# Attention output turned into channel order through DRAM instead of on TensorE

### What does this kernel compute?

```python
h = layernorm(x)
q, k, v = (h @ W.T + bias for W, bias in ((Wq, bq), (Wk, bk), (Wv, bv)))  # 16 heads of 8 channels
scores = einsum('bqhd,bkhd->bhqk', q, k) * attn_scale
scores = where(mask, -inf, scores)            # a mask of causal kind, the same for all
out = einsum('bhqk,bkhd->bqhd', softmax(scores), v).reshape(B, T, C)
x = x + layernorm(out @ Wo.T + bo)
...                                           # then x + layernorm(experts(layernorm(x)))
```

### What does the change do?

The attention output of each head group is written to DRAM as it lies and read back in two parts: the sums of all heads as a 128x64 tile, which one reciprocal inverts, and the 8 rows of each head as a 128x512 tile in channel order. The inverted sums are written to DRAM and read back with each head's row repeated 8 times, and one product makes the normalised output in channel order. The value bias is multiplied with the output weights once at the start and added to the row of the output bias.

```diff
-USES = ["xT", "otr0", "otr1", "otr2", "q", "otr3", "k", "onT", "oproj", "v", "xfT", "logits"]
+USES = ["xT", "q", "k", "oproj", "v", "xfT", "logits"]
...
+        o_kept = nc.dram_tensor("o_kept", [G * HG, VW, T], F32, kind="Internal").ap()
+        inv_kept = nc.dram_tensor("inv_kept", [H, T], F32, kind="Internal").ap()
...
         @block.sync
...
+            def write_o(b, g):
+                sp.wait_ge(o_evacuated, b * G + (g + 1))
+                carry_wait()
+                if g == 0 and not (isinstance(b, int) and b == 0):
+                    sp.wait_ge(o_in, 16 * b)
+                    carry_wait()
+                sp.dma_start(o_kept[HG * g:HG * (g + 1), :, :], o_raw[:, g, :]).then_inc(o_written[g], 16)
+
+            def turn_o(b):
+                for g in range(G):
+                    sp.wait_ge(o_written[g], 16 * b + 17)
+                    carry_wait()
+                sp.wait_ge(o_scaled, b + 1)
+                carry_wait()
+                sp.dma_start(sums[:, :], o_kept[:, D, :]).then_inc(sums_in, 16)
+                sp.dma_start(oT_in[:, :], o_kept[:, 0:D, :]).then_inc(o_in, 16)
+                sp.wait_ge(sums_inverted, b + 1)
+                carry_wait()
+                sp.dma_start(inv_kept.rearrange("h (c q) -> (h c) q", c=D), sums_inv[:, :]).then_inc(inv_written, 16)
+                sp.wait_ge(inv_written, 16 * b + 17)
+                carry_wait()
+                sp.dma_start(inv_in, inv_kept.unsqueeze(1).broadcast_to([H, D, T])).then_inc(inv_read, 16)
...
             with sp.Fori(1, B - 1) as b:
                 for g in range(G):
+                    write_o(*((b, g - 1) if g else (b - 1, G - 1)))
+                    if g == 0:
+                        turn_o(b - 1)
                     place_group(b + 1, g)
                 save_xf(b - 1, use_number(b, "xfT"))
...
         @block.tensor
-            def o_transposes(b, t, number):
...
-                    if g == 1 and tail:
-                        o_transposes(b - 1, 2, use("otr2"))
                     if g == 2 and tail:
+                        pe.wait_ge(o_scaled, b + 1)
                         project_tokens(use("oproj"), 3, oT)
...
-                    if g == 0 and tail:
-                        o_transposes(b - 1, 0, use("otr0"))
-                    if g == 1 and tail:
-                        transpose_tiles(use("onT"), on)
...
             project_tokens(use_number(None, "v"), 2, xnT)
+            pe.wait_ge(bv_spread, 1)
+            nc.tensor.matmul(ps_b[1][:, 0:C], spare[:, 1, 0:P], wa[:, 3, :], start=True, stop=True
+                             ).then_inc(bv_projected, 1)
...
                 if (b, p) == (0, 8):
+                    pe.wait_ge(cT_ready, 2)
+                    pe.wait_ge(o_scaled, B + 1)
                     project_tokens(use_number(B, "oproj"), 3, oT)
...
         @block.scalar
-            def evacuate_onT(number):
...
             def evacuate_o(b, g):
                 act.wait_ge(pv_done, (b * G + g) * NT + NT)
+                act.wait_ge(o_written[g], 16 * b + 1)
                 nc.scalar.activation(o_raw[:, g, :], ps_o[:, :], ACT.Identity).then_inc(o_evacuated, 1)
...
         @block.vector
-            def normalise_o(b, t, number):
...
+            def invert_sums(b):
+                dve.wait_ge(sums_in, 16 * b + 16)
+                dve.wait_ge(inv_written, 16 * b + 1)
+                nc.vector.reciprocal(sums_inv[:, :], sums[:, :]).then_inc(sums_inverted, 1)
+
+            def scale_o(b):
+                dve.wait_ge(o_in, 16 * b + 16)
+                dve.wait_ge(inv_read, 16 * b + 16)
+                nc.vector.tensor_tensor(oT[:, :], oT_in[:, :], inv_in, ALU.mult).then_inc(o_scaled, 1)
...
                         if m == 1:
                             if g == 1 and stage:
                                 split_qk_lo(b + 1, use("q"), 0)
+                            if g == 1 and tail:
+                                invert_sums(b - 1)
...
                         if m == 5:
-                            if g == 0 and tail:
-                                normalise_o(b - 1, 1, use("otr1"))
+                            if g == 1 and tail:
+                                scale_o(b - 1)
...
+            nc.vector.tensor_tensor(row[:, 0:C], ps_b[1][:, 0:C], row[:, 0:C], ALU.add).then_inc(row_ready, 1)
...
-                if (b, p) in ((0, 0), (0, 1), (0, 3), (0, 4)):
-                    t = ((0, 0), (0, 1), (0, 3), (0, 4)).index((b, p))
-                    normalise_o(LAST, t, use_number(B, f"otr{t}"))
+                if (b, p) == (0, 2):
+                    invert_sums(LAST)
+                if (b, p) == (0, 6):
+                    scale_o(LAST)
```

More of the change, by code:

```diff
@@ L69, in exp_bank @@
     return v % 2 if v < SHIFT_PLACE else (v + 1) % 2
-USES = ["xT", "otr0", "otr1", "otr2", "q", "otr3", "k", "onT", "oproj", "v", "xfT", "logits"]
-TAIL = ("otr0", "otr1", "otr2", "otr3", "onT", "oproj", "xfT", "logits")
+USES = ["xT", "q", "k", "oproj", "v", "xfT", "logits"]
+TAIL = ("oproj", "xfT", "logits")
 STAGE = ("xT", "q", "k", "v")
@@ L188, in block_kernel @@
         o_raw = sb("o_raw", [P, G, T])
-        rsum = sb("rsum", [P, NT, H])
+        sums = sb("sums", [P, H * T // P])
+        sums_inv = sb("sums_inv", [P, H * T // P])
+        oT_in = sb("oT_in", [P, T])
+        o_kept = nc.dram_tensor("o_kept", [G * HG, VW, T], F32, kind="Internal").ap()
+        inv_kept = nc.dram_tensor("inv_kept", [H, T], F32, kind="Internal").ap()
         oT = sb("oT", [P, T])
@@ L202, in block_kernel @@
         after = sb("after", [P, 5, T])
-        on, att, attn_n, xf = (after[:, i, :].rearrange("p (t c) -> p t c", t=NT) for i in range(4))
+        inv_in = after[:, 0, :]
+        att, attn_n, xf = (after[:, i, :].rearrange("p (t c) -> p t c", t=NT) for i in range(1, 4))
         gexp = after[:, 4, :].rearrange("p (b t e) -> p b t e", b=B, t=NT)
@@ L257, in block_kernel @@
         xn_ready, attn_normed, x2_ready, xf_ready = sem("xn_ready"), sem("attn_normed"), sem("x2_ready"), sem("xf_ready")
+        o_written = [sem(f"o_written{g}") for g in range(G)]
+        o_in, sums_in, inv_written, inv_read = sem("o_in"), sem("sums_in"), sem("inv_written"), sem("inv_read")
         sums_inverted, logit_max, gate_exp = sem("sums_inverted"), sem("logit_max"), sem("gate_exp")
+        o_scaled, bv_spread, bv_projected, row_ready = (
+            sem("o_scaled"), sem("bv_spread"), sem("bv_projected"), sem("row_ready"))
         logits_shifted = sem("logits_shifted")
@@ L269, in block_kernel @@
         xf_in = [sem("xf_in0"), sem("xf_in1")]
-        wait_carrier = [sem("wait_carrier_dve"), sem("wait_carrier_pool")]
+        wait_carrier = [sem("wait_carrier_dve"), sem("wait_carrier_pool"), sem("wait_carrier_sp")]
         out_ready, stored = sem("out_ready"), sem("stored")
@@ L302, in _ @@
             sp.sem_inc(stored, 1)
+            for g in range(G):
+                sp.sem_inc(o_written[g], 1)
+            sp.sem_inc(o_scaled, 1)
+            sp.sem_inc(inv_written, 1)
             sp.dma_start(xall[:, 0:NT, :], x_dram[:, 0:NT, :]).then_inc(x_first, 16)
@@ L343, in _, with carry_wait @@
                 place_group(0, g)
+            def carry_wait():
+                sp.sem_inc(wait_carrier[2], 1)
+            def write_o(b, g):
[6 more added lines that the diff above has]
+            def turn_o(b):
+                for g in range(G):
+                    sp.wait_ge(o_written[g], 16 * b + 17)
[10 more added lines that the diff above has]
+                sp.dma_start(inv_in, inv_kept.unsqueeze(1).broadcast_to([H, D, T])).then_inc(inv_read, 16)
             def save_xf(b, number):
@@ L362, in _ @@
             for g in range(G):
+                if g:
+                    write_o(0, g - 1)
                 place_group(1, g)
@@ L370, in _ @@
             load_xf(1, 1)
+            write_o(B - 2, G - 1)
+            turn_o(B - 2)
+            for g in range(G - 1):
+                write_o(LAST, g)
             save_xf(B - 2, use_number(LAST, "xfT"))
+            write_o(LAST, G - 1)
+            turn_o(LAST)
             load_xf(2, 0)
@@ L544, in iteration @@
                     scores_ahead(2)
-                    if g == 1 and tail:
-                        o_transposes(b - 1, 3, use("otr3"))
                     scores_T(b, g, 4)
@@ L572, in iteration @@
                     scores_T(b, g, 9)
-                    if g == 0 and tail:
-                        o_transposes(b - 1, 1, use("otr1"))
                     scores_T(b, g, 10)
@@ L593, in _ @@
                 scores(0, 1, u)
+            pe.wait_ge(row_ready, 1)
             shift_rows(0, 0)
@@ L678, in last_misc_before_c @@
             def last_misc_before_c(b):
-                return {0: use_number(LAST, "logits"), 1: use_number(B, "otr1"), 2: use_number(B, "oproj"),
+                return {0: use_number(LAST, "logits"), 1: use_number(LAST, "logits"), 2: use_number(B, "oproj"),
                         3: use_number(B, "logits")}[b]
```

(21 more changed lines are left out.)

### What did one profiled run look like?

How to read it: one execution, slowest core, us unless ns; L and a number is a source line. 1 busy time by engine, 2 the same in 40 slices (tenths; PEclk the granted TensorE clock), 3 DMA queues, 4 the chain that set the end, 5 groups by cost and what they waited for, 6 DMA issues and landing times.

```text
span 647.5 us, 12361 instructions
## 1 busy us (share of the span) xinstructions
PE 590.2 (91%) x3624; PEld 383.9 (59%) x3624; DVE 469.6 (73%) x941; ACT 362.6 (56%) x649; POOL 306.4 (47%) x449
## 2 busy tenths in 40 slices
PE   3588999999999999999999999878998879999993
PEld 2254556556556556655655656445876568888882
DVE  3776666876867867877877777894697987667764
ACT  3056676666656665665765756645546345555551
POOL 5713444534533632642552553543474435556653
PEclk9999999999989989999999999959999979999997
DMA  8320210220220220221221223000102011011001
GB/s 271 94 37 18 53 30 19 54 61 16 53 61 7 57 40 26 52 41 36 49 43 38 48 43 105 2 26 8 32 2 82 1 49 27 24 49 49 6 10 32
DMA packets 20717, 28.33 MB, mean 44 GB/s; under 512 B 4273, under 2 KB 9041, under 8 KB 20561
## 3 DMA queue, kind: packets, MB, share of 16 engines
q1 hardware_dynamic: 20688, 28.00, 17.8%
HBM read 9.11 MB, written 6.29 MB: 24 GB/s over the span
## 4 chain that ended last, share of the span: by engine, by line
PE 63%; DVE 18%; POOL 6%; issue 5%; ACT 5%; DMA 1%; SPq 0%; DVEq 0%; ACTq 0%; POOLq 0%
PE ps_b L473 11%; PE ps_o L489 10%; PE ps_a L440 9%; DVE negmax L961 4%; PE ps_a L400 4%; PE ps_a L402 4%; PE ps_a L401 4%; PE ps_a L443 4%; DVE after L923 3%; PE ps_m L499 2%; DVE bst L913 2%; PE ps_o L400 2%; PE ps_o L401 2%; PE ps_o L402 2%; POOL rstd L1274 2%
## 5 line engine op out<-in xcount | busy, mean ns | idle before, releaser
L768 ACT ACTIVATE pt<-ps_b 128x512 f32<-128x512 f32 (+1 forms) x352 | 190.9, 558 | 127.8 <-PE ps_b L473 123.5
L961 DVE TENSOR_REDUCE negmax<-ps_a 128x2 f32<-128x1024 f32 (+2 forms) x192 | 196.9, 1041 | 47.3 <-PE ps_a L443 45.3
L473 PE MATMUL ps_b<-qd,km 104*128 104x256 f32 (+3 forms) x512 | 169.7, 391 | 5.4 <-ACT pt L768 4.1
L1397 POOL TENSOR_TENSOR km<-pt,km 128x512 fp32r<-128x512 f32 x72 | 93.3, 1295 | 87.9 <-ACT km L859 86.9
L473 PEld LDWEIGHTS ps_b<-qd,km 104*128 104x128 f32 x512 | 85.8, 196 | 74.9 <-ACT pt L768 37.2
L440 PE MATMUL ps_a<-km,qd 96*128 96x512 f32 (+1 forms) x352 | 116.3, 405 | 14.0 <-DMA km<-qk_split 7.3
L1297 POOL TENSOR_SCALAR_AFFINE_SELECT pt<-pt 64x512 f32<-64x512 f32 x128 | 88.4, 691 | 76.5 <-ACT pt L768 56.3
L489 PE MATMUL ps_o<-pt,vaug 128*32 128x512 f32 (+3 forms) x1024 | 98.6, 460 | 1.8 <-POOL pt L1302 1.8
L852 ACT ACTIVATE pt<-ps_a,b13c 128x512 f32<-128x512 f32 x72 | 49.2, 685 | 63.3 <-PE ps_a L402 63.1
L1193 DVE SCALAR_TENSOR_TENSOR pt<-ps_a,b13c,pt 128x512 f32<-128x512 f32 x64 | 47.9, 748 | 39.6 <-PE ps_b L625 29.8
L440 PEld LDWEIGHTS ps_a<-km,qd 96*128 96x128 f32 x352 | 63.3, 200 | 20.5 <-DVE negmax L961 10.4
(11 more groups left out here) (142 smaller groups left out, 810.5 us busy)
## 6 DMA issues: line engine op xcount, KB each, us to landing
qd<-qk_split SPq DMA_DIRECT2D x32, 128.0 KB
km<-qk_split SPq DMA_DIRECT2D x128, 32.0 KB
qd<-qk_split SPq DMA_DIRECT2D x32, 64.0 KB
km<-qk_split SPq DMA_DIRECT2D x128, 16.0 KB
xfT_kept<-xfs_hi SPq DMA_DIRECT2D x8, 256.0 KB, 2.1
xfT_kept<-xfs_lo SPq DMA_DIRECT2D x8, 256.0 KB, 2.2
xfT_hi<-xfT_kept SPq DMA_DIRECT2D x8, 256.0 KB, 3.1
xfT_lo<-xfT_kept SPq DMA_DIRECT2D x8, 256.0 KB, 3.3
```

What stands on the lines that cost most here:

```text
L473: last = nc.tensor.matmul(bank[:, i * width:i * width + width], km[0:ROWS_SHIFTED, g, j, P * k:P * k + P], qd[0:ROWS_SHIFTED, g, 0:width], ...
L768: nc.scalar.activation(pt[:, k, heads[0]:heads[0] + len(heads), T - width:T], src, ACT.Exp).then_inc(exps_done, 1)
L961: nc.vector.tensor_reduce(negmax[:, g % 2, t, heads[0]:heads[0] + len(heads)], src, AX.X, ALU.max, negate=True).then_inc(maxes_done, 1)
L1397: nc.gpsimd.tensor_tensor(h_lo[p % 3], hbuf[p % 3], h_hi[p % 3].bitcast(F32), ALU.subtract).then_inc(h_split, 1)
```

### How long did it take before?

| | before |
|---|---|
| median of three runs | 649.75 us |
| profiled execution, its own time | 649.92 us |
| its span | 647.5 us |
| TensorE matmuls busy | 590.2 us (91%) |
| VectorE busy | 469.6 us (73%) |
| ScalarE busy | 362.6 us (56%) |
| GpSimd busy | 306.4 us (47%) |
| granted clock, mean | 0.967 |
| the chain that ended last | PE 63%, DVE 18%, POOL 6%, issue 5%, ACT 5%, DMA 1% |

### What was expected?

TensorE was taken to set the pace in attention. Six middle iterations 11.4 us, the seventh about 1, the last batch among the experts about 1.5, less about 0.5 at the start: 13.4 us together, so 636.3 us, range 630 to 646.

### Faster or slower?

New time over old: 0.9842, so faster.

| | before | after |
|---|---|---|
| median | 650.12 us (4 runs) | 639.41 us (4 runs, 638.62 to 640.95) |
| ratio, 95% interval | | 0.9842 (0.9814 to 0.987) |
| span of the profiled execution | 647.5 us | 636.6 us |
| matmuls busy | 590.2 us | 570.9 us |
| VectorE busy | 469.6 us | 462.7 us |

A forecast was written before the change was run, and what follows sets the result against it.

The forecast's parts named there:

- six middle batches: Middle iterations of the batch loop: six at 1.9 us each were to give 11.4 us.
- the seventh iteration: The iteration where VectorE routes and sets the pace: was to gain about 1 us.
- TensorE sets the pace, and the transposes are on its path: Attention stage: the chain of waits runs almost wholly through TensorE's matmuls; twenty 128x128 transposes per batch come off it.
- A batch gives 2.4 us of TensorE's time: Each batch: four sets of transposes at 0.5 us plus the normalised output's set at 0.44 us, together 2.4 us.
- 0.5 us a batch goes back because keys are placed late: Start of the next batch: TensorE comes earlier, key transfers not by as much; 0.5 us a batch taken back.
- The net 1.9 us a batch: Middle iterations: gain per batch taken into the sum, after 0.5 us was taken back from 2.4 us.
- The trip fits into the time there is: Last head group's evacuation to output projection: two DRAM trips, about 10.4 us, fit into about 16 us.
- such a stall among the experts: Rival: sync queue places keys 2.5 us late in seven iterations, stalls VectorE once; 18 us or more, near 654; slower: 0.09.
- The experts gain 1.5 us, the start loses 0.5: Last batch's turn among the experts was to gain about 1.5 us; the bias row at the start to cost about 0.5.

### Why was the prediction right in the total, and what missed in it?

The change turns the attention output through DRAM instead of by twenty transposes per batch on TensorE, and the kernel went from 650.1 to 639.4 us (ratio 0.984, interval 0.981 to 0.987), where 636.3 was forecast. **The main cause is TensorE's time for the sixteen transposes that turned the output into token order.** With only the transposes taken out of the old kernel, and all other old work kept in kind, it took 637.9 us, beside 650.4 for the old kernel; with the transposes put back into the new kernel, unread, it took 648.7. VectorE's lighter load and the DMA trip are not needed for the gain and don't make it.

The total came out near the forecast partly by luck. The six middle batches gave 7.6 us where 11.4 had been counted and the seventh iteration took 0.6 more where 1 less had been; the experts and the start gave 3.8 where 1.0 had been counted, and not all of that is the change's.

- *TensorE sets the pace, and the transposes are on its path.* Right for sixteen of twenty. Cut a batch into four stretches, from one evacuation of a head group's output by ScalarE to the next: the first stretch held the sixteen that turn the output into token order, the second the four that turn the normalised output back. The first fell from 13.39 to 12.00 us with the change, and to 12.07 with the transposes alone taken out of the old kernel.
- *A batch gives 2.4 us of TensorE's time, five sets of four transposes at the length that the chain gives them.* This step failed: 1.31 us came, and 1.44 with the trip's DMAs left out. The set that turned the normalised output was counted at 0.44 us and gave none: its stretch took 11.43 us with it and 11.44 without, and 11.44 again with it put back into the new kernel. The other four sets were counted at 2.0 us and gave 1.39. The lengths had been read rightly, since the old chain gives those four 2.10 us in one batch; the mistake was to take time on the chain for time that comes back. Part of it was a wait: with a shortened evacuation in the old kernel the first set held 0.44 us of the chain instead of 0.66. And in the new kernel the chain runs through ScalarE at this place, which evacuates the output (0.60 us), copies the shift rows, which are the next head group's row maxima (0.58 us), and goes on with exponentials before TensorE's scores (start, us, what):

```profile
239.26 0.05 ACT o_raw L805
...
239.88 0.07 ACT qd L787
...
240.49 0.61 ACT pt L799
...
241.14 0.66 PE ps_b L526 x4
```

  With the four sets put back into the new kernel, which hold 1.76 us of the chain, the stretch grew by 1.01 only. When a shortened evacuation let the copy begin 0.20 us earlier in the new kernel, the two stretches shrank by 0.16 and 0.19 us. The chain had named TensorE because TensorE was busy; the transposes partly filled a time that ScalarE set.
- *0.5 us a batch goes back because keys are placed late.* This failed too, the other way: without the whole trip a middle batch was 0.13 us shorter (47.94 against 48.07 us), and from the last issue that places keys to TensorE's start on that batch there were 2.71 us, before 2.59. The 0.64 us that had been read as that transfer's length is what its issue held the queue; the traces give no time for its landing. The net 1.9 us a batch was too high by 0.6, and not by more, since the wrong deduction covered part of the error in the gross sum.
- *The trip fits into the time there is.* Right in the middle batches, where VectorE waited for it once, 0.8 us; from the evacuation to VectorE's product it took 14.0 us (191.16 to 205.18), and the output projection began at 207.51. Wrong in the seventh iteration. There the sync queue first waits for the kept expert inputs, then issues four loads for the experts, and only then the write of the last group, as the chain of the new kernel shows (start, us, what):

```profile
382.30 2.24 DMA xfT_kept<-xfs_lo
384.56 0.35 SPq L397
...
386.45 4.44 DMA o_kept<-o_raw
...
391.42 2.09 DMA sums<-o_kept
```

  The write was issued 3.1 us after the evacuation's start, where it is 0.7 in a middle batch, and landed after 4.44 us instead of 2.0, and VectorE stood, as its timeline shows:

```profile
393.53 0.55 DVE L996 RECIPROCAL sums_inv<-sums 128x64 f32<-128x64 f32 x1 [2.85 <-DMA sums<-o_kept]
```

  The prediction had feared such a stall among the experts; it came here, and the chain runs through it. The iteration was to gain 1 us and took 0.6 more (47.86 to 48.45). What the stall cost stays open, and so does whether the change helped or hurt there: that iteration took from 47.4 to 54.3 us over the traces of this study, and without the trip, where no such wait can be, it took 49.8.
- *The experts gain 1.5 us, the start loses 0.5.* The experts took 2.7 us less: about 1.3 in the first 50 us, which hold the last batch's transposes, and 1.5 later, where the code is the same and the granted clock was 0.95 before and 0.97 after. So about half of it is not shown to be the change's. The start was 1.1 us shorter (94.65 to 93.55), which is less than its scatter: it took 96.4 us in both traces of the new kernel with transposes put back, whose work up to there is the same. What the row of the bias costs is not shown.

The Trainium skill, in Perfetto Trace Analysis, Identifying the Most-Contended Engine, warns that the busy share of matmuls does not measure how close a kernel is to its limit, as they are pipelined. This case agrees: the old kernel's second stretch shows TensorE busy for all of its 11.43 us, and without four of its transposes it took 11.44.

### What carries over to other kernels?

A chain of waits names the engine that was at work, not what would have held the next instruction had that work been gone. Before counting an engine's removed work at its length, ask at each place what the next instruction on it needs besides, and when that is ready; work that stands while another engine is still on its way to the same point is free already (0.44 us of transposes gave 0.00 here). A trip through DRAM of about 14 us could be hidden in the middle of this pipelined loop, but its writes are issued behind whatever the same queue was given first (four loads held the last one up here), so the iterations at the edge of the loop need their own look.

### What had not been expected of the hardware

A 256 KB write to DRAM that took 2.0 us in the median took 4.44 us when it was issued right behind four loads of 256 KB each. In the seventh iteration the granted clock fell to 0.63 on the mean in the stretch from 418 to 432 us of the trace after (and to 0.62 from 429 to 440 us before), a mean between the two levels of 1.2 and 2.4 GHz. TensorE had waited there for VectorE's routing, 4.8 us at once in the trace after, and the four transposes right behind that wait held 1.13 us of the chain where the four in a middle batch's second stretch held 0.44. The iteration's length, 47.4 to 54.3 us, is not ordered by its mean clock: 47.43 us at 0.78 without the transposes, 51.22 at 0.83 with one set put back. Why it scatters stays open.
